# Decay and scores of a batch are ordered further ahead, triangles are loaded per tile, and the first steps get new places

**Profiler page.** The page is one execution under the profiler, slowest core; times in us unless marked ns, Lnnn a source line. Parts: engine busy times, 40 slices in busy tenths (PEclk is TensorE's granted clock), DMA queues, the critical chain, the costliest instruction groups (busy, mean ns, idle before and its releaser), DMA issues.

```text
span 686.0 us, 21577 instructions
## 1 busy us (share of the span) xinstructions
PE 591.2 (86%) x9190; PEld 499.2 (73%) x9190; DVE 390.2 (57%) x1153; ACT 312.9 (46%) x538; POOL 154.3 (22%) x169
## 2 busy tenths in 40 slices
PE   4689894989998989978996999789979886989997
PEld 4478784768786768867885878577868665868786
DVE  0798026817844485468535854584648564764442
ACT  3343542423464554736462746244635452335343
POOL 1078522312231013201320142012211221001000
PEclk9999997999999699989997999897999998999999
DMA  5820012050023002300221022102020113010000
GB/s 175 219 58 1 3 22 42 9 91 3 2 38 66 2 9 33 61 13 9 34 53 20 11 33 39 35 10 32 20 54 9 29 22 55 10 28 15 10 6 9
DMA packets 82512, 23.78 MB, mean 35 GB/s; under 512 B 71536, under 2 KB 78960, under 8 KB 82416
## 3 DMA queue, kind: packets, MB, share of 16 engines
q1 hardware_dynamic: 82416, 22.39, 16.2%
HBM read 17.14 MB, written 5.24 MB: 33 GB/s over the span
## 4 chain that ended last, share of the span: by engine, by line
PE 49%; DVE 20%; issue 10%; DMA 8%; SPq 5%; ACT 4%; POOL 3%; DVEq 0%; POOLq 0%; ACTq 0%
PE bank L1230 15%; PE bank L1255 5%; DMA unit<-scratch 5%; PE bank L1420 4%; DVE prod L1019 4%; DVE xinv L1022 3%; PE bank L1265 3%; PE recur_ps L1368 2%; PE bank L1300 2%; DMA scratch<-nmat 2%; PE recur_ps L1356 2%; PE bank L1320 2%; SPq L509 2%; POOL sq L643 2%; PE bank L1301 2%
## 5 line engine op out<-in xcount | busy, mean ns | idle before, releaser
L1230 PE MATMUL bank<-x,w_taps 128*128 128x256 f16 x1728 | 226.2, 285 | 9.7 <-DVE w_taps L927 5.9
L1230 PEld LDWEIGHTS bank<-x,w_taps 128*128 128x128 f16 x1728 | 167.9, 101 | 44.2 <-issue 9.4
L643 POOL TENSOR_TENSOR sq<-kq 128x512 f32<-128x512 f32 x64 | 70.2, 1099 | 341.8 <-ACT kq L742 333.8
L1022 DVE TENSOR_TENSOR xinv<-xinv,prod 128x30 f32<-128x30 f32 (+7 forms) x240 | 72.3, 301 | 8.3
L1019 DVE TENSOR_TENSOR prod<-xinv,unit 128x30 f32<-128x30 f32 (+7 forms) x240 | 64.5, 269 | 3.5
L742 ACT ACTIVATE kq<-bank 128x512 f32<-128x512 f32 x64 | 37.9, 596 | 56.7 <-PE bank L1230 56.4
L1255 PE MATMUL bank<-x,w_taps 128*128 128x256 f16 x416 | 55.8, 283 | 0.0
L1265 PE MATMUL bank<-ones,sq 128*64 128x1 f32 x1024 | 36.7, 201 | 13.2 <-POOL sq L643 13.1
L1265 PEld LDWEIGHTS bank<-ones,sq 128*64 128x64 f32 x1024 | 34.3, 143 | 17.9 <-issue 15.6
L1044 DVE TENSOR_TENSOR keyd<-bank,dend 128x512 f32<-128x512 f32 x32 | 22.0, 689 | 43.5 <-PE bank L1327 43.5
L1255 PEld LDWEIGHTS bank<-x,w_taps 128*128 128x128 f16 x416 | 39.1, 101 | 6.7
(11 more groups left out here) (150 smaller groups left out, 972.0 us busy)
## 6 DMA issues: line engine op xcount, KB each, us to landing
unit<-scratch SPq DMA_DIRECT2D x16, 256.0 KB, 4.4
kq<-in_L_attn_conv_k SPq DMA_DIRECT2D x8, 256.0 KB, 8.2
kq<-in_L_attn_conv_q SPq DMA_DIRECT2D x8, 256.0 KB, 9.0
scratch<-nmat SPq DMA_DIRECT2D x64, 32.0 KB, 1.7
xinv<-scratch SPq DMA_DIRECT2D x16, 128.0 KB, 3.6
scratch<-xinv SPq DMA_DIRECT2D x32, 64.0 KB, 2.7
umat<-scratch SPq DMA_DIRECT2D x64, 32.0 KB, 2.0
nmat<-in_L_attn_x SPq DMA_DIRECT2D x4, 256.0 KB, 3.7
```

Source lines behind the costliest of these rows:

```text
L643: nc.gpsimd.tensor_tensor(sq[:, pos % 2, :].rearrange("p (n t) -> p n t", t=2 * C), src, src, ALU.mult).then_inc(sq_done, 1)
L1022: vec.tensor_tensor(xinv[:, 0:rows, i + 1:B], xinv[:, 0:rows, i + 1:B], cut, ALU.add).then_inc(inv_step, 1)
L1230: last = mm(proj_bank[proj_use[b, pos] % 2][:, slot * BT:(slot + 1) * BT], w_taps[:, 2 * pos + slot, w_part, j, :], x16[:, x_part, b * BT ...
```

**Old kernel.**

| | before |
|---|---|
| median of 3 executions | 691.14 us (688.46 to 691.25) |
| profiled execution, own time | 687.78 us |
| its span | 686.0 us |
| mean granted clock of TensorE | 0.938 |
| TensorE busy | 591.2 us (86%) |
| VectorE busy | 390.2 us (57%) |
| ScalarE busy | 312.9 us (46%) |
| GpSimd busy | 154.3 us (22%) |

**Computes.**

```python
q = l2norm(silu(causal_conv4(x @ Wq)));  k = l2norm(silu(causal_conv4(x @ Wk)))
v = silu(causal_conv4(x @ Wv))
alpha = exp(-exp(A_log) * softplus(x @ Wa + dt_bias));  beta = 2 * sigmoid(x @ Wb)
for t in range(T):                                  # per head, state is 32 x 128
    state = alpha[t] * (state - beta[t] * outer(state @ k[t], k[t])) + beta[t] * outer(v[t], k[t])
    o[t] = state @ q[t]
y = (rmsnorm(o) * o_norm_w * silu(x @ Wg)) @ Wo
x = layernorm(x + y)
h = relu(s0 * concat([x, -x]) @ sign(k0)) * 2
h = relu(s1 * h @ sign(k1)) * 2
out = layernorm(x + s2 * h @ sign(k2))
```

**Patch.** The planned start of the program moves from -82 to -92. In the first steps, two steps of batch 1 instead of four stand among those of batch 0, and logs, decay, scores, loads and inversion of batch 0 get new planned times. Decay and scores of a batch b from 2 on move from 70 and 64 ahead of its first chunk to 80 and 74; those of batch 1 now follow the same rule. The load of the triangles, once a batch at 57 ahead, becomes one load per tile, at 69 and 63 ahead; it is still four DMAs, of half the size. The inversion still starts at 52 ahead and is planned over 35 instead of 37. Projections of batches 3 to 7 are spread over 65.2 units each instead of 69.15, from 10 instead of 4 on.

```diff
-START = -82.0
-SPREAD = 4.61
+START = -92.0
+LEAD = 84.0
...
-    t, behind = START, 0
+    t = START
     for pos in range(NSTEP):
-        step(t, 0, pos, 3.0)
+        step(t, 0, pos, 3.6)
+        t += 3.6
+        if pos == 3:
+            for n in range(2):
+                step(t, 1, n, 2.7)
+                t += 2.7
+    t = START + 40.0
+    for pos in range(2, NSTEP):
+        step(t, 1, pos, 3.0)
         t += 3.0
-        if pos % 4 == 3:
-            for n in range(2):
-                step(t, 1, behind, 2.0)
-                behind += 1
-                t += 2.0
-    for pos in range(behind, NSTEP):
-        step(t, 1, pos, 3.2)
-        t += 3.2
...
     for n in range(TPB):
-        relate(START + 40.0 + 4.0 * n, n)
-        relate(START + 66.0 + 5.0 * n, TPB + n)
-    put(START + 52.0, "units", 0, 0)
-    invert(START + 55.0, 0, 18.0)
-    blocks_in(START + 76.0, 0)
+        relate(START + 42.5 + 3.5 * n, n)
+        put(START + 52.0 + 3.0 * n, "units", 0, n)
+    invert(START + 60.0, 0, 20.0)
+    blocks_in(START + 84.0, 0)
...
-    project(2, lambda pos: START + 56.0 + 3.2 * pos if pos < 8 else 7.0 * (pos - 8))
+    project(2, lambda pos: START + 61.0 + 3.0 * pos if pos < 8 else 2.0 + 7.0 * (pos - 8))
...
     for b in range(1, batches):
         t = PHASE * CPB * b
+        for n in range(TPB):
+            relate(t - LEAD + 4.0 + 6.0 * n, TPB * b + n)
+            put(t - LEAD + 15.0 + 6.0 * n, "units", b, n)
         if b >= 2:
-            for n in range(TPB):
-                relate(t - 70.0 + 6.0 * n, TPB * b + n)
             put(t - 50.0, "vals", b, 0)
-        put(t - 57.0, "units", b, 0)
-        invert(t - 52.0, b, 37.0)
-        blocks_in(t - 11.0, b)
+        invert(t - 52.0, b, 35.0)
+        blocks_in(t - 12.0, b)
         cross(t - 6.0, TPB * b)
+    begin, span = 10.0, (PHASE * CPB * (batches - 1) - LEAD - 10.0) / (batches - 3)
     for b in range(3, batches):
-        project(b, steady(4.0 + PHASE * SPREAD * (b - 3), PHASE * SPREAD))
+        project(b, steady(begin + span * (b - 3), span))
...
-            def units(b):
-                for tile in range(TPB * b, TPB * b + TPB):
-                    sp.wait_ge(unit_out[tile % TPG], 16 * 4 * (tile // TPG + 1))
-                    if b >= 1:
-                        sp.wait_ge(block_out[(tile - TPB) % TPG], 16 * 2 * ((tile - TPB) // TPG + 1))
-                if b == 0:
+            def units(b, n):
+                tile = TPB * b + n
+                sp.wait_ge(unit_out[tile % TPG], 16 * 4 * (tile // TPG + 1))
+                if b >= 1:
+                    for before in range(TPB * (b - 1), TPB * b):
+                        sp.wait_ge(block_out[before % TPG], 16 * 2 * (before // TPG + 1))
+                else:
                     sp.wait_ge(mlpw_done, 2)
+                us = slice(4 * H * n, 4 * H * (n + 1))
                 for q in range(2):
-                    sp.dma_start(xinv[side(q), :, :], parity(scratch[0, b % 2], q)).then_inc(unit_in, 16)
-                    sp.dma_start(unit[side(q), :, :].rearrange("p i t -> p (i t)"), scratch[0, b % 2]).then_inc(unit_in, 16)
+                    own = slice(C * q + us.start, C * q + us.stop)
+                    sp.dma_start(xinv[own, :, :], parity(scratch[0, b % 2, us], q)).then_inc(unit_in, 16)
+                    sp.dma_start(unit[own, :, :].rearrange("p i t -> p (i t)"), scratch[0, b % 2, us]).then_inc(unit_in, 16)
...
-                    dve.wait_ge(unit_in, 16 * 4 * (b + 1))
+                    dve.wait_ge(unit_in, 16 * 4 * TPB * (b + 1))
```

More of the change, by code:

```diff
@@ L155, in step @@
             put(t + span + 3.3, "norm2", b, pos // 2)
-    t, behind = START, 0
+    t = START
     for pos in range(NSTEP):
-        step(t, 0, pos, 3.0)
-        t += 3.0
-        if pos % 4 == 3:
-            for n in range(2):
-                step(t, 1, behind, 2.0)
-                behind += 1
-                t += 2.0
-    for pos in range(behind, NSTEP):
-        step(t, 1, pos, 3.2)
-        t += 3.2
-    put(START + 37.0, "cum", 0, 0)
+        step(t, 0, pos, 3.6)
[7 more added lines that the diff above has]
+        step(t, 1, pos, 3.0)
+        t += 3.0
+    put(START + 40.3, "cum", 0, 0)
     for b in range(2):
-        put(START + 39.5 + 19.5 * b, "logs", b, 0)
-        put(START + 42.5 + 19.5 * b, "cneg", b, 0)
-        put(START + 52.0 + 14.0 * b, "vals", b, 0)
+        put(START + 41.5 + 22.5 * b, "logs", b, 0)
+        put(START + 44.0 + 23.0 * b, "cneg", b, 0)
+        put(START + 55.0 + 16.0 * b, "vals", b, 0)
     for n in range(TPB):
-        relate(START + 40.0 + 4.0 * n, n)
-        relate(START + 66.0 + 5.0 * n, TPB + n)
-    put(START + 52.0, "units", 0, 0)
-    invert(START + 55.0, 0, 18.0)
-    blocks_in(START + 76.0, 0)
+        relate(START + 42.5 + 3.5 * n, n)
+        put(START + 52.0 + 3.0 * n, "units", 0, n)
+    invert(START + 60.0, 0, 20.0)
+    blocks_in(START + 84.0, 0)
     for hh in range(2):
-        put(START + 56.0 + 3 * hh, "keys", 0, hh)
+        put(START + 60.0 + 3 * hh, "keys", 0, hh)
     for k, name in enumerate(("read", "readq", "gpq")):
-        put(START + 60.0 + 1.5 * k, name, 0, 0)
-    cross(START + 78.0, 0)
-    project(2, lambda pos: START + 56.0 + 3.2 * pos if pos < 8 else 7.0 * (pos - 8))
+        put(START + 66.0 + 1.5 * k, name, 0, 0)
+    cross(START + 88.0, 0)
+    project(2, lambda pos: START + 61.0 + 3.0 * pos if pos < 8 else 2.0 + 7.0 * (pos - 8))
     for c in range(CPG * groups):
@@ L505, in to_units @@
                 if b >= 2:
-                    sp.wait_ge(unit_in, 16 * 4 * (b - 1))
+                    sp.wait_ge(unit_in, 16 * 4 * TPB * (b - 1))
                 for n in range(4):
@@ L551, in _ @@
                 elif name == "units":
-                    units(s)
+                    units(s, i)
                 elif name == "blocks":
```

**After the run.** Faster: a run takes 3.0% less time than it did.

The changed kernel took 670.43 us (median of 4, 666.23 to 675.06) against 691.19 us (688.46 to 694.08): a ratio of 0.970, with a 95% interval of 0.963 to 0.978.

A forecast was written before the change was run, and what follows sets the result against it. The prediction took TensorE (591 of 686 us busy), broken once per batch by one stall, to bound the kernel's steady part. Its terms: 691 - 26 - 5 - 3 + 8 = 665 us, range 645 to 684 us.

The forecast's parts named there:

- its term: Cross matmul behind VectorE's wait for triangles: landing the loads earlier takes most of 30.2 us off the path, say 26.
- The way by which the wait reaches TensorE: Second tile's cross block: its transpose stands behind VectorE's 44.6 us wait, so TensorE stands 30.2 us at the cross matmul.
- the three smaller terms: Last batch's decay, 5 us gained; start of batch 0, 3 us gained; TensorE's next limits, 8 us back.
- a term counted as nothing, the clock: TensorE's clock, 0.87 in the window with the stall and 1.00 in the next: nothing counted for it.
- The last batch's 5 us: Last batch's decay, where GpSimd stood 12.8 us: projections end earlier, 5 us gained of TensorE's 9.5 us idle.
- The start: Start of the kernel: batch 0 has two steps of batch 1 fewer ahead of it, 3 us gained.
- What is given back: TensorE's next limits: decay and scores share VectorE with the previous inversion's end, twice the load issues; 8 us back.

**Why the prediction was right.**

The change was forecast at 665 us, within 645 to 684; it took 670.4 us. Direction, the wait and the size of its term held. The way by which the wait reaches TensorE was drawn too narrow, the three smaller terms came out wrong, and a term counted as nothing, the clock, made up for most of that. Without it the measured terms would give about 681 us (691.2 - 27.6 + 17.7 - 0.5), still inside the range; that the time came so near to 665 us was luck.

**The main cause.** Before the change VectorE stood at the start of seven of the eight inversions until the triangles had come back from DRAM, 44.6 us in 7 times, and what stood behind that wait in its fixed order held up ScalarE and TensorE. The change ends the wait but for 4.4 us in batch 0, and TensorE's waits at the two cross matmuls of the steady part fall with it from 34.0 to 6.4 us. That this is what counts is shown by two runs. When the inversion of the kernel before was only planned 8 units later, so that the wait fell to 1.3 us in the steady part, the kernel took 671.9 us against 690.0. When the change kept everything but its lead, the wait was back at 33.0 us there and the kernel took 692.1 us against 686.7.

**The way of the stall was too narrow.** The forecast had TensorE blocked through one instruction, the transpose for the cross matmul. With that transpose alone moved ahead of the wait, TensorE's 27 us wait did not vanish: it moved to the next cross matmul, 31.8 us, because ScalarE stood for layer-norm statistics behind the same wait; the time was 685.9 against 686.7 us, no difference that can be told. The size of the term was still right: 26 us were counted, and the steady waits at both cross matmuls together fell by 27.6 us (from 27.1 and 6.9 to 0 and 6.4).

**The last batch's 5 us were counted twice.** The forecast credited 5 us to the end of GpSimd's 12.8 us wait for norms, from 9.5 us in which TensorE was idle in that stretch. But 6.3 us of those 9.5 were the same stall at the cross matmul, already in the 26 us. While GpSimd stood there, from 538.7 to 551.5 us, none of TensorE's waits was longer than 1.3 us. In the change without its lead GpSimd waited 5.6 us instead of 12.8, and the kernel was no faster.

**The start gave 0.5 us, not 3.** The forecast counted 3 us because two steps of batch 1 fewer stand ahead of batch 0. The first inversion did end 2.9 us sooner (131.8 instead of 134.6 us), but the queue then issued batch 1's triangle loads ahead of the loads that bring batch 0's inverses back, which started at 140.4 us as before (140.6). With these put first they started at 136.3 us and the first state came 4.1 us sooner (2.3 us in a second run with that order).

**What is given back was 18 us, not 8.** The forecast set 8 us against the gain for the limits that TensorE meets next. TensorE's other steady waits rose from 23.6 us (57.6 in all less the two cross waits) to 41.3 us (47.7 less 6.4); the largest new one, 8.7 us, is the scores' wait for a PSUM bank beside the linear maps, where the lead has put them: all four runs with the lead have these 8.7 us, and none of the four without. It is not the lead's alone: with only the inversion planned later, the transpose of the outputs waited 22.0 us instead of 7.7. The forecast had the direction, that TensorE, 86% busy, meets its next limits when one stall goes, but no row from which to size it.

**The clock, counted as nothing, gave about 8 us.** In the two profiled executions the granted clock in the steady part rose from 0.93 to 0.97, and busy time for nearly the same work fell by 7.9 us. The direction repeats: in the three kernels profiled with the wait (before, with the transpose moved, without the lead) TensorE was busy 447.6 to 454.9 us in the steady part, in the five without it 439.6 to 445.1 us. The size does not: with the loads put late, the waits of TensorE were nearly those of the change, and it was busy 5.4 us longer at a clock of 0.95. The clock has two levels, 1.2 and 2.4 GHz. Around one stall of the kernel before (window, length, busy time by engine, clock, DMA share, GB/s) it went like this:

```profile
340.00:358.00 18.00, 18.00 (x383) 15.51 (x380) 8.25 (x23) 12.24 (x21) 4.09 (x5) 1.00 0.14 26
...
365.20:369.00 3.80, 3.80 (x97) 3.66 (x98) 3.53 (x16) 1.25 (x4) 0.00 (x0) 0.50 0.02 4
```

TensorE was busy without a break up to 358 us at the upper level, stood idle for 5.6 of the next 7.2 us, and was busy without a break again from 365.2 us, but at the lower level. The Trainium skill, "TensorE: Matmul & The Clock Gate", section "HAM oscillation — how this bites in real kernels", says that idle gaps of TensorE bring the lower clock on; by that rule a stall costs more than its own length, and the trace agrees for this stall. That the whole rise comes from the missing stalls was not isolated by a run, and the gain does not hang on it: with only the inversion planned later, 13.3 of the steady part's 16.6 us were idle time and 3.3 busy time.

Together, in the two profiled executions: -27.6 + 17.7 - 7.9 - 0.5 = -18.3 us; the span fell by 17.9.

**What to carry to other kernels.**

When engines run fixed orders, read a wait by what stands behind it, not only by who shows as waiting: a wait of VectorE for a DMA held TensorE, and moving the one instruction it visibly blocked only moved the wait to the next. Then take the wait away at its root, by more work between the request and its use; here, planning the consumer later was worth as much as planning the producer earlier, for one line. The Trainium skill, "Trainium Architecture — The Big Picture", section "Inside one NeuronCore", says that engines have streams of their own and meet only through semaphores; the trace agrees, and shows the other side, that one semaphore can chain three of them: in one batch, with the transpose moved, VectorE stood 6.6 us for its triangles, ScalarE 8.3 us for the statistics behind them and TensorE 5.7 us for ScalarE.

Count each stretch of idle time once: attribute it to the instruction that ends it before a second term is drawn from the same window. And put a price on what comes next: of the 27.6 us taken off here, 17.7 came back as other waits.

**What the runs showed of the hardware.**

The widest steps of the inversion on VectorE (114 to 128 elements on each of 128 partitions) take about 0.28 us each, but about 1.0 us where they start while GpSimd is at work. The timeline of VectorE in the first inversion of the kernel after (start us, length us):

```profile
114.47 0.28 DVE L1022 TENSOR_TENSOR prod<-xinv,unit 128x128 f32<-128x128 f32 x1
114.79 1.04 DVE L1025 TENSOR_TENSOR xinv<-xinv,prod 128x128 f32<-128x128 f32 x1
115.86 1.01 DVE L1022 TENSOR_TENSOR prod<-xinv,unit 128x120 f32<-128x120 f32 x1
116.90 1.01 DVE L1025 TENSOR_TENSOR xinv<-xinv,prod 128x120 f32<-128x120 f32 x1
117.94 0.29 DVE L1022 TENSOR_TENSOR prod<-xinv,unit 128x126 f32<-128x126 f32 x1
```

The same stretch on GpSimd:

```profile
114.64 1.04 POOL L646 TENSOR_TENSOR sq<-kq 128x512 f32<-128x512 f32 x1 [1.39 <-PE bank L1268]
115.64 1.09 POOL L660 TENSOR_TENSOR g_tri<-g,tri 128x512 f32<-128x512 f32 x1
116.69 1.08 POOL L668 TENSOR_TENSOR dec<-cneg,later 128x512 f32<-128x512 f32 x1
```

Each long step lasts about as long as a GpSimd instruction beside it, and the step after the last of them is short again. The Trainium skill, "SBUF — State Buffer", section "Who interferes with whom", says that a VectorE instruction with two SBUF inputs and a GpSimd instruction that reads SBUF share an interface that one of them holds to its end; the trace agrees, with 1.0 us beside 0.28.
